# Transposing the first expert block pairs of layer 1 one pair ahead instead of two

## The edit

For the first pairs the loop transposes and splits one pair ahead: iterations 0, 1 and 2 take pairs 1, 2 and 3, iteration 3 takes pairs 4 and 5, and from iteration 4 on it is again pair i+2. All three engines follow the same list. The transposes of pair 1 leave the stretch ahead of the loop, and the shared expert's last down product (`shared_down(3)`) moves from ahead of the loop into iteration 0, behind the transposes of pair 1. No product, copy or transfer is added or taken away.

```diff
+        def rows_behind(i):
+            return [i + 1] if i < 3 else [4, 5] if i == 3 else [i + 2] if i + 2 < NPAIR else []
...
 # TensorE
                 block_transposes(0)
                 shared_down(2)
-                shared_down(3)
-                block_transposes(1)
 
                 pe.wait_ge(s.hid, 2)
                 for i in range(NPAIR):
...
-                    if i + 2 < NPAIR:
-                        block_transposes(i + 2)
+                    for k in rows_behind(i):
+                        block_transposes(k)
+                    if i == 0:
+                        shared_down(3)
...
 # ScalarE
                 rows_upper(0)
-                rows_upper(1)
                 for i in range(NPAIR):
                     if i:
                         block_hidden_upper(i - 1)
                     block_gates(i)
-                    if i + 2 < NPAIR:
-                        rows_upper(i + 2)
+                    for k in rows_behind(i):
+                        rows_upper(k)
                     if i:
                         block_rows(i - 1)
...
 # VectorE
                 rows_lower(0)
-                rows_lower(1)
                 for i in range(NPAIR):
                     if i:
                         block_hidden_lower(i - 1)
                     block_hidden(i)
-                    if i + 2 < NPAIR:
-                        rows_lower(i + 2)
+                    for k in rows_behind(i):
+                        rows_lower(k)
                     if i == 0:
                         for t in range(4, NT):
                             shared_add(t)
```

## The program it belongs to

```python
def _L1_ffn_ref(x, Wr, bias, Wg, Wu, Wd, sWg, sWu, sWd):
    xt = x.reshape(b * s, h)                       # 1024 x 256
    probs = jax.nn.softmax(xt @ Wr.T + bias, axis=-1)
    topk_val, topk_idx = jax.lax.top_k(probs, 2)
    w = topk_val / (jnp.sum(topk_val, axis=-1, keepdims=True) + EPS)
    g = jnp.einsum('th,ehi->tei', xt, Wg)
    u = jnp.einsum('th,ehi->tei', xt, Wu)
    y = jnp.einsum('tei,eih->teh', silu(g) * u, Wd)
    routed = ...                                   # w-weighted sum of the two chosen y
    shared = silu(xt @ sWg) * (xt @ sWu) @ sWd
    return (routed + shared).reshape(b, s, h)
...
x = x + jnp.tanh(g_ffn[1]) * _L1_ffn_ref(_layernorm(x), ...)
```

## Baseline

| | before |
|---|---|
| median of 3 runs | 490.54 us (489.98 to 490.69) |
| the profiled execution | 490.92 us, span 489.1 us |
| busy share: PE / DVE / ACT / POOL | 92% / 69% / 39% / 42% |
| granted TensorE clock from 405 to 470 us | 1.00 |
| PE busy, 420 to 430 us / 430 to 440 us | 7.71 us / 9.91 us |
| the first of 31 `xg` gathers / the first of 16 `fg` gathers starts at | 412.66 us / 464.03 us |

### Its profile

The page is one execution under the profiler, slowest core; times in us unless marked ns, Lnnn a source line. Parts: engine busy times, 40 slices in busy tenths (PEclk is TensorE's granted clock), DMA queues, the critical chain, the costliest instruction groups (busy, mean ns, idle before and its releaser), DMA issues.

```text
span 489.1 us, 9620 instructions
## 1 busy us (share of the span) xinstructions
PE 449.6 (92%) x3452; PEld 364.0 (74%) x3452; DVE 335.3 (69%) x773; ACT 192.2 (39%) x379; POOL 205.4 (42%) x179
## 2 busy tenths in 40 slices
PE   4989999999999999998999989999989999799940
PEld 4856766765765679987989978888749998799830
DVE  5858767767766675779777956556576778666643
ACT  2341241241251540332433246666467432366620
POOL 1596235235237110264563003534218622776274
PEclk9999999999999999999999999999999989999975
DMA  8420220220420800001210135241232230467764
GB/s 272 135 78 1 79 78 0 78 78 0 142 85 18 292 1 2 0 1 34 65 32 1 64 157 166 84 137 57 93 134 66 96 111 12 111 166 166 132 205 138
DMA packets 22224, 43.63 MB, mean 89 GB/s; under 512 B 3408, under 2 KB 12752, under 8 KB 22192
## 3 DMA queue, kind: packets, MB, share of 16 engines
q1 hardware_dynamic: 19936, 37.03, 22.9%
q0 software_dynamic: 2256, 6.16, 6.0%
HBM read 35.06 MB, written 8.13 MB: 88 GB/s over the span
## 4 chain that ended last, share of the span: by engine, by line
PE 65%; DVE 10%; issue 10%; POOL 8%; DMA 4%; ACT 1%; POOLq 1%; SPq 0%; DVEq 0%
PE ps L613 13%; PE ps L615 12%; PE ps L614 12%; PE ps L760 6%; PE ps L671 4%; PE ps L738 3%; POOL fg L595 3%; DMA xg<-xn_rows,idx 2%; PE ps L683 2%; POOL probs L480 2%; PE ps L693 2%; DVE PT_lo L1578 2%; POOL experts_split L503 1%; PE ps L704 1%; PE ps L634 1%
## 5 line engine op out<-in xcount | busy, mean ns | idle before, releaser
L471 POOL TENSOR_TENSOR qc<-qc,qs 128x512 f32<-128x512 f32 x32 | 40.3, 1281 | 70.0 <-DVE qs L1636 70.0
L613 PE MATMUL ps<-xs_hi,A_hi 128*128 128x512 f32 x128 | 52.7, 412 | 1.7 <-DVE xs_lo L1569 1.5
L480 POOL TENSOR_TENSOR probs<-probs,rowrec 128x512 f32<-128x512 f32 x28 | 28.6, 1042 | 60.6 <-DVE rowrec L1609 60.5
L615 PE MATMUL ps<-xs_hi,A_lo 128*128 128x512 f32 x128 | 50.1, 391 | 0.0
L614 PE MATMUL ps<-xs_lo,A_hi 128*128 128x512 f32 x128 | 50.0, 391 | 0.0
L1597 DVE TENSOR_REDUCE rowmax<-ps 128x8 f32<-128x512 f32 x32 | 22.0, 686 | 28.3 <-PE ps L671 28.3
L584 POOL DMA_INDIRECT xg<-xn_rows,idx x31 | 30.0, 968 | 25.3 <-DVE idx L1901 12.7
L1578 DVE TENSOR_TENSOR N_lo<-ps,N_hi 128x512 fp32r<-128x512 f32 (+2 forms) x32 | 17.5, 548 | 30.3 <-ACT N_hi L1177 30.2
L503 POOL TENSOR_TENSOR experts_split<-experts_raw,experts_split 128x768 fp32r<-128x768 f32 (+1 forms) x16 | 29.1, 1837 | 19.4 <-ACT experts_split L1177 19.4
L613 PE MATMUL ps<-N_hi,PT_hi 128*128 128x256 f32 x128 | 36.5, 285 | 0.0
L615 PE MATMUL ps<-N_hi,PT_lo 128*128 128x256 f32 x128 | 36.2, 283 | 0.0
(11 more groups left out here) (225 smaller groups left out, 1239.5 us busy)
## 6 DMA issues: line engine op xcount, KB each, us to landing
W<-attn SPq DMA_DIRECT2D x8, 672.0 KB, 4.2
W<-attn SPq DMA_DIRECT2D x16, 320.0 KB, 4.0
W<-attn SPq DMA_DIRECT2D x8, 608.0 KB, 3.9
y_rows<-yout SPq DMA_DIRECT2D x15, 256.0 KB, 3.3
WF<-ffn SPq DMA_DIRECT2D x8, 384.0 KB, 4.1
experts_raw<-ffn SPq DMA_DIRECT2D x2, 1536.0 KB, 6.9
experts_raw<-ffn SPq DMA_DIRECT2D x2, 1152.0 KB, 5.5
y_rows<-no_rows SPq DMA_DIRECT2D x1, 1920.0 KB, 11.0
```

Of the source, the lines that this page charges most:

```text
L471: nc.gpsimd.tensor_tensor(qc[:, j, tk], qc[:, j, tk], qs[:, 1 - j, tk], ALU.add).then_inc(at[0].turned, 1)
L480: nc.gpsimd.tensor_tensor(part, part, rowrec[:, 4 * h:4 * h + 4, :].unsqueeze(3).to_broadcast([P, 4, 2, L]), ALU.mult).then_inc(s.p, 1)
L613: nc.tensor.matmul(dst, lhs[0], rhs[0], start=start, stop=False)
L615: return nc.tensor.matmul(dst, lhs[1], rhs[0], start=False, stop=stop)
```

## On the chip

About level: a run takes 0.40% more time than it did.

| | before | after |
|---|---|---|
| median of 7 runs each, on the same chips | 490.36 us | 492.46 us |
| ratio, 95% interval | | 1.0040 (1.0023 to 1.0058) |
| the profiled execution, its span | 490.92 us, 489.1 us | 491.6 us, 489.8 us |

The change makes the kernel slower by 0.40%, about 2.0 us (1.1 to 2.8 us). A second set of runs gave a ratio of 1.0064 (1.0041 to 1.0087).

A forecast was written before the change was run, and what follows sets the result against it. The prediction took the pair loop, carried by TensorE, then stores and final gathers, as the bound. 0.1 us won at pair 1 and three 4.05 us steps put pair 4 1.3 us late: 491.7 us, range 490.6 to 492.7 us.

The forecast's parts named there:

- That two waits would go, for a gather and for a hidden part: TensorE, first pairs: waits of 1.09 us (gather ahead of pair 2's transposes) and 0.83 us (hidden low part) go away.
- That a step one pair ahead costs 4.05 us: Loop, pair 1's product to pair 4's: three steps, each waiting for its own rows' whole path, about 4.05 us each.
- That pair 1's product would start 0.1 us earlier than before: Loop start: pair 0's product near 418.5, then 3.1 us for pair 1's rows; its product near 421.6, 0.1 us won.
- That pair 4's product would be 1.3 us late: Loop, pair 4's gate-up product: 421.6 + 12.15 = 433.75 against 432.44 us, 1.3 us late.
- That the old order behind pair 4 adds nothing: Loop from pair 4 on: old order, delay passes to the last needed store, less perhaps 0.1 us absorbed by a gather wait.
- The strongest case for the other side: First pairs: low part sooner, steps 3.3 us, both waits saved; kernel 489.6 us; chance 0.08 for faster by over 0.2%.
- The rival, that the new start of the loop costs the time: Loop start, rival from the follow-ups: pair 1's late transposes and moved shared product cost 1.0 to 3.0 us; no chance given.

## Afterwards

### Why the forecast of a slower kernel was right, and too small

**The main cause of the 2.0 us lost (0.40%) is that TensorE's gate-up products in the first iterations now wait for the path of their own rows.** The rows of pair i+1 are transposed only behind pair i's product; ScalarE then copies them, VectorE takes them behind pair i's hidden values, and only then can pair i+1's product start. In the kernel before, they were transposed an iteration earlier. After the change the products of pairs 0 to 4 wait 3.8 us in all for this, where the kernel before waited 1.1 us for a gather and 0.8 us for a hidden part. From one pair's product to the next, the steps from pair 2 on took 4.07, 4.53 and 3.41 us, against 3.14, 3.31 and 3.01 us before: 2.6 us in three steps. With the short lead alone, and everything ahead of the loop as it was, the kernel took 1.0037 of the time before (1.0020 to 1.0055); with the lead kept four iterations longer it took 1.018 (1.0143 to 1.0217). The cost grows with the number of iterations with the short lead. By the traces, counted from the shared expert's third down product, just ahead of the loop, the end of the span came 2.6 us later with the change than in the second trace of the kernel before, and 1.4 us later with the short lead alone in iterations 1 to 3. The other 1.2 us come with pair 1, whose rows are transposed only in iteration 0: it too waits for its own rows. They are not the moved shared product's, since with that put back the trace shows the same way to the end, 73.44 us. Nor is it the clock: from 405 to 468 us the granted clock was 1.00 in all eight traces.

**That two waits would go, for a gather and for a hidden part: right.** Both are gone, and in the changed kernel they bought nothing. (With the short lead alone and the old start, pair 1's product did start 0.56 us earlier, and the next steps lost it again.) Before, the step from pair 1 to pair 2 took 4.09 us because four adds of the shared expert's output kept VectorE busy; afterwards it took 4.04 us because of the rows. One limit took the place of the other.

**That a step one pair ahead costs 4.05 us, put together from the rows of one iteration of the kernel before: right for two of three.** The rows give 429.68 - 425.83 + 0.25 = 4.10 us, so the sum was rounded down by 0.05 us a step. The steps took 4.04 and 4.07 us, in a second trace 3.99 and 4.11 us. The third took 4.53 us, or 4.29 us in the second trace. In it the transposes of two pairs began 2.31 us behind the product's start (431.64 - 429.33) and not 1.8 us, with 0.39 us of idle time ahead of them that no wait explains; they are late on the very path that now counts. In the second trace that idle time is missing and they began 2.07 us behind the product's start. In the kernel before, gaps of that kind (0.36 us once) stood where VectorE and not they held up the next product.

**That pair 1's product would start 0.1 us earlier than before: wrong.** Counted from the shared product ahead of the loop, it starts at 4.89 us and not at the forecast 4.3 us; before it was 4.46 us. Pair 0's product started 0.2 us later than the sum had it, and from there to pair 1's product took 3.47 us and not 3.1 us, with 0.17 us idle ahead of the transposes.

**That pair 4's product would be 1.3 us late: this is the term that was mis-sized; it was 2.5 us late** (17.53 against 15.00 us; 2.2 us in the second trace). The 1.2 us between forecast and first trace are: 0.57 us at pair 1, 0.49 us in the three steps (12.64 and not 12.15 us), and 0.16 us because the start of pair 4's product in the kernel before was read too late, from a piece of the chain of waits that begins within the product. The product's first row in the timeline starts at 432.28 us, the piece at 432.44 us.

**That the old order behind pair 4 adds nothing: wrong by 0.4 us.** The next step took 3.41 us, with 0.28 us idle ahead of its transposes, before the pace fell to the 2.9 to 3.1 us of before. At pair 12 the changed kernel is 3.0 us late (41.90 against 38.92 us), in a second trace 2.5 us. The time forecast, 491.7 us, stood for 1.2 us of loss; 492.46 us was measured, 2.1 us above the median of before, inside the range. Luck has a part in that: the range allowed a loss of 2.2 us, and the second set of runs lost 3.1 us by the ratio; it too ended inside the range (492.25 us), because the kernel before ran faster there (488.85 us).

**The strongest case for the other side, that the low part would be ready sooner once VectorE had no queue: it did not come.** VectorE was idle 0.53 us ahead of the hidden values of pair 1, so it had no queue there, and the step still took 4.04 us, because the path goes through the product, the tanh, the two hidden operations and the low part one after the other.

**The rival, that the new start of the loop costs the time, holds for a part.** With the lead of two pairs restored in iteration 0, and pair 1's late transposes and the moved shared product kept, the ratio was 1.0030 (1.0012 to 1.0047), about half of the change's loss in the same set of runs. In the trace pair 2's product was back in its old place to 0.01 us and pair 12's to 0.1 us, so with two pairs ahead the start costs 0.1 us by the trace and 0.6 us by times among executions of like clock; the 0.5 us between the two stay open. With the short lead there is no slack to take up a late pair 1. Its product started 0.9 to 1.0 us later than with the short lead alone, and at the end of the span the distance was 1.2 us. So the start costs little by itself and about 1.2 us together with the short lead, both times by the traces. The move of the shared product does little in the loop either way: put back, pair 1's product started within 0.1 us of where it had been, though the kernel's median was 1.2 us higher (four executions, not clear of noise).

### What to carry to other kernels

In a loop whose engines each run a list in order, ask of every lead how long the path of the coming operands is, beside the length of one iteration. Here 4.0 to 4.2 us stood against 3.0 us, so a lead of one iteration exposed 1.0 to 1.2 us in each, and a lead of two none. A wait that the profile shows in one iteration is worth nothing if another bound stands right behind it in that step. And a length that was off the critical path, like 0.8 us of a shared product or a gap of 0.4 us, gets its price from the waits around it: in the trace the product's was zero, and the gap of 0.39 us, there in one trace and missing in the other, went with 0.24 us (4.53 against 4.29 us).

### What the runs showed of the hardware

The work ahead of the loop is the same in all eight traces, and they reached the loop at times that differed by up to 2.7 us. A part was there early: one ScalarE operation that all kernels have came at 383.58 us in the second trace of the change and at 385.12 us in the first of the kernel before. The rest comes around 400 us, ahead of all that the change touches, where the granted clock of TensorE differs. The busy time of PE and its granted clock in four stretches, first for the second trace of the kernel before (columns: stretch, its length, PE busy with instructions, granted clock, DMA share, GB/s):

```profile
390.00:396.00 6.00, 6.00 (x43) 1.00 0.47 135
396.00:399.00 3.00, 2.79 (x17) 0.67 0.52 180
399.00:402.00 3.00, 3.00 (x16) 0.50 0.01 3
402.00:405.00 3.00, 3.00 (x30) 0.69 0.00 0
```

and for the second trace of the change:

```profile
390.00:396.00 6.00, 5.88 (x40) 1.00 0.43 137
396.00:399.00 3.00, 2.92 (x26) 1.00 0.49 175
399.00:402.00 3.00, 1.68 (x15) 1.00 0.01 3
402.00:405.00 3.00, 2.05 (x24) 1.00 0.00 0
```

In the first the clock stands at its lower level, 1.2 GHz, from 399 to 402 us, and the engine never rests; in the second it keeps 2.4 GHz and TensorE has time to spare in that stretch. Ahead of the fall TensorE had been busy for 6.00 us of 6 and 2.79 us of 3, at first with 128x512 products and then with the router's small ones. At 384 us these two executions were 0.55 us apart (384.13 and 383.58 us), at the third down product 1.85 us (417.51 and 415.66 us). Not every fall of the clock costs as much: the first trace of the kernel before, with 0.56 from 399 to 402 us and 0.87 from 402 to 405 us, was 1.54 us behind the second trace of the change at 384 us and 1.62 us at the third down product. Over both chips the kernel before took 490.3 us in the median where the mean granted clock was 0.979 or less (23 executions), and 488.6 us where it was 0.982 or more (22). So 0.35% goes with the granted clock, nearly as much as with the change, and two kernels are better compared among executions of like clock. The sorting is rough: the mean also holds the end of the span, where TensorE has no work and the clock stood at 0.50 from 475 us on, and the change's first trace, at 0.980 and so in neither group, has 0.50 from 399 to 402 us as well. Sorted so, the change costs 2.2 us (six executions against 23) and the short lead alone 1.3 us (ten against 23). The page "TensorE: Matmul & The Clock Gate" of the Trainium skill says, in its section "What's actually happening", that the clock has these two levels, and that the monitor behind them runs free of the kernel, so that the switch comes at another place from run to run. The traces agree: from 399 to 402 us one and the same program, the changed kernel, had 0.50 in its first trace and 1.00 in its second.

A gather of 128 rows late in the loop took 7.06 us to land, where the median of all was 3.4 us. TensorE waited for it in one trace of the kernel before (0.29 us) and not in the other, so an absent wait of this kind in one trace proves little.
